# Attention's last four heads: values with queries on partitions, and region copies moved from ScalarE to VectorE

### What is the reference?

```python
logits = jnp.einsum('bqhd,bkhd->bhqk', q, k) * scale
w = jax.nn.softmax(logits, axis=-1)
attn = jnp.einsum('bhqk,bkhd->bqhd', w, v)
attn = attn.reshape(b, n, N_HEADS * HEAD_DIM)
return attn @ Wout + bout
...
x = x + jnp.tanh(g_xattn[1]) * attention(_layernorm(x), ctx_1024, ...)
x = x + jnp.tanh(g_ffn[1]) * experts(_layernorm(x), ...)
```

### Which lines change?

The last set of heads (28 to 31) is no longer computed as rows of region 3. Its exponentials are now the weights (128x128) and `v_ones` is streamed (32 columns), so queries come out on partitions, in a bank of their own, without a transpose. It is split in two calls, `last_values(0)` and `last_values(1)`. The rows of region 3 that belong to the last set are still copied and transposed, and not used. VectorE makes all region copies, ScalarE makes none. VectorE divides the second half of the heads in three parts instead of one: 8 heads, 4 heads, and the 4 heads of the new bank.

```diff
-            def region_rows(start, end):
-                act.wait_ge(pv_done, 2 * end)
-                ch.then(act.activation(o_rows[:, start:end, :],
-                                       O_BANKS[start][:, 0:(end - start) * T].rearrange("p (r l) -> p r l", l=T),
-                                       ACT.Copy), o_copied)
...
-                if m == HALF_TURN:
-                    region_rows(0, 2)
-            for region in (2, 3):
-                region_rows(region, region + 1)
...
+            def region_rows(start, end, sets):
+                dve.wait_ge(pv_done, sets)
+                ch.then(dve.tensor_copy(o_rows[:, start:end, :],
+                                        O_BANKS[start][:, 0:(end - start) * T].rearrange("p (r l) -> p r l", l=T)), o_copied)
+
+            region_rows(0, 2, 4)
             dve.wait_ge(bias_ready, 1)
...
-            for half in range(2):
-                if half:
-                    dve.wait_ge(x_b_turned, 1)
-                    ch.then(dve.tensor_copy(x_bt[:, :, :], XB_BANK[:, 0:HALVES * T].rearrange("p (e l) -> p e l", e=HALVES)))
-                dve.wait_ge(o_turned, half + 1)
-                heads = slice(half * NH // 2, (half + 1) * NH // 2)
-                o_half = OT_BANKS[half][:, 0:2 * T].rearrange("p (h c) -> p h c", h=NH // 2)
-                ch.then(dve.reciprocal(recip[:, heads], o_half[:, :, HD]))
-                ch.behind()
-                ch.then(dve.tensor_tensor(attn[:, heads, :], o_half[:, :, 0:HD],
-                                          recip[:, heads].unsqueeze(2).broadcast_to([P, NH // 2, HD]), ALU.mult), attn_ready)
+            region_rows(2, 3, 6)
+            region_rows(3, 4, 7)
+
+            def normed(of, heads, done=None):
+                ch.then(dve.reciprocal(recip[:, heads], of[:, :, HD]))
+                ch.behind()
+                ch.then(dve.tensor_tensor(attn[:, heads, :], of[:, :, 0:HD],
+                                          recip[:, heads].unsqueeze(2).broadcast_to([P, of.shape[1], HD]), ALU.mult), done)
+
+            o_half = [to[:, 0:2 * T].rearrange("p (h c) -> p h c", h=NH // 2) for to in OT_BANKS]
+            dve.wait_ge(o_turned, 1)
+            normed(o_half[0], slice(0, NH // 2), attn_ready)
+            dve.wait_ge(x_b_turned, 1)
+            ch.then(dve.tensor_copy(x_bt[:, :, :], XB_BANK[:, 0:HALVES * T].rearrange("p (e l) -> p e l", e=HALVES)))
+            dve.wait_ge(o_turned, 2)
+            normed(o_half[1][:, 0:8, :], slice(16, 24))
+            normed(o_half[1][:, 8:15:2, :], slice(24, 31, 2))
+            dve.wait_ge(pv_done, SETS)
+            normed(LAST_BANK.rearrange("p (s r c) -> p s r c", s=4, r=2)[:, :, 1, :], slice(25, 32, 2), attn_ready)
...
             def values(g):
...
-                if g == SETS - 1:
-                    for turn in range(2):
-                        pe.wait_ge(exp_done, 2 * g + 1 + turn)
-                        for kt in range(2):
-                            for s in range(2):
-                                last = head_values(g, 2 * turn + s, kt)
...
+            def last_values(turn):
+
+                pe.wait_ge(o_copied, 1)
+                pe.wait_ge(exp_done, PAIRS - 1 + turn)
+                for s in range(2 * turn, 2 * turn + 2):
                     for kt in range(2):
-                        for s in range(4):
-                            last = head_values(g, s, kt)
-                last.then_inc(pv_done, 1)
+                        last = pe.matmul(LAST_BANK[:, s * BLOCK:(s + 1) * BLOCK], p_exp[:, (PAIRS - 2 + turn) % EXP_RING, s % 2, kt, :],
+                                         v_ones[:, kt, NH - 4 + s, :], start=(kt == 0), stop=(kt == 1))
+                if turn:
+                    last.then_inc(pv_done, 1)
...
             for r in range(2):
                 rows_turned(r)
-            values(SETS - 1)
+            last_values(0)
             rows_b_turned()
             rows_turned(2)
             attn_turn(0)
+            last_values(1)
             rows_turned(3)
             out_product_turned(0)
             attn_turn(1)
```

More of the change, by code:

```diff
@@ L293, in program @@
         S1_BANKS, S2_BANKS, MT_BANK, O_BANKS = bank[0:3], (bank[4], bank[5], bank[6]), bank[7], (bank[3], bank[3], bank[7], bank[1])
-        MT_BANKS_DVE, OT_BANKS, AT_BANKS, Z_BANK, ZT_BANKS, XB_BANK = (bank[7], bank[1], bank[2]), (bank[5], bank[6]), (bank[0], bank[4]), bank[0], (bank[5], bank[7]), bank[2]
+        MT_BANKS_DVE, OT_BANKS, AT_BANKS, Z_BANK, ZT_BANKS, XB_BANK, LAST_BANK = (bank[7], bank[1], bank[2]), (bank[5], bank[6]), (bank[0], bank[4]), bank[0], (bank[5], bank[7]), bank[2], bank[3][:, 0:T]
         K_BANK, V_BANK, Q_MEAN_BANK, ROT_BANK = bank[6], bank[2], bank[0], bank[2]
@@ L327, in program @@
         QUERIES_AT = {0: 3, 2: 4, 3: 5, 4: 6, 6: 7}
-        HALF_TURN = PAIRS - 3
         def group_heads(j):
@@ L1342, in head_values @@
                                  v_ones[:, kt, 4 * g + s, :], p_exp[:, (2 * g + s // 2) % EXP_RING, s % 2, kt, :],
-                                 start=(g in FIRST_IN_BANK and kt == 0), stop=(g % 2 == 1 and kt == 1),
+                                 start=(g in FIRST_IN_BANK and kt == 0), stop=((g % 2 == 1 or g == SETS - 2) and kt == 1),
                                  skip_group_check=True)
@@ L1349, in values @@
                     pe.wait_ge(q_copied, 8)
-                if g == SETS - 1:
-                    for turn in range(2):
-                        pe.wait_ge(exp_done, 2 * g + 1 + turn)
-                        for kt in range(2):
-                            for s in range(2):
-                                last = head_values(g, 2 * turn + s, kt)
-                else:
-                    pe.wait_ge(exp_done, 2 * g + 2)
+                pe.wait_ge(exp_done, 2 * g + 2)
+                for kt in range(2):
+                    for s in range(4):
+                        last = head_values(g, s, kt)
+                last.then_inc(pv_done, 1)
[3 more added lines that the diff above has]
+                for s in range(2 * turn, 2 * turn + 2):
                     for kt in range(2):
-                        for s in range(4):
-                            last = head_values(g, s, kt)
-                last.then_inc(pv_done, 1)
+                        last = pe.matmul(LAST_BANK[:, s * BLOCK:(s + 1) * BLOCK], p_exp[:, (PAIRS - 2 + turn) % EXP_RING, s % 2, kt, :],
+                                         v_ones[:, kt, NH - 4 + s, :], start=(kt == 0), stop=(kt == 1))
+                if turn:
+                    last.then_inc(pv_done, 1)
             def rows_turned(r):
@@ L1374, in attn_turn @@
                 pe.wait_ge(max_done, PAIRS)
-                pe.wait_ge(exp_done, PAIRS)
+                if half:
+                    pe.wait_ge(exp_done, PAIRS)
                 pe.transpose(AT_BANKS[half][:, 0:T],
```

### What did one profiled run look like?

One profiled execution on the slowest core, in us unless ns is written; L12 is line 12 of the kernel. 1 busy time (PEld: TensorE's weight loads), 2 busy tenths in 40 slices (PEclk: granted clock), 3 DMA queues, 4 the chain that ended last, 5 costly groups with the idle time before them and its releaser, 6 DMA issues.

```text
span 108.5 us, 2235 instructions; the slowest of 8 cores (106.6 to 108.5 us)
## 1 busy us (share of the span) xinstructions
PE 101.4 (93%) x797; PEld 68.8 (63%) x797; DVE 69.6 (64%) x174; ACT 71.4 (66%) x156; POOL 46.4 (43%) x87
## 2 busy tenths in 40 slices
PE   5899989999999999999999998898899999999990
PEld 2468433568889765676769853556676675558870
DVE  1099899928999628997651148399889448743201
ACT  4477989399998067797859641789997723533310
POOL 6396569986999960694000005556420000000000
PEclk9999999599999999999999999999999999999999
DMA  2899999999999999811355400000000000000001
GB/s 37 249 138 281 272 299 333 332 305 315 270 345 354 304 322 318 302 44 37 108 139 145 145 12 0 0 6 0 0 6 0 6 0 0 3 0 0 0 3 48
DMA packets 5691, 14.86 MB, mean 137 GB/s; under 512 B 736, under 2 KB 2528, under 8 KB 5608
## 3 DMA queue, kind: packets, MB, share of 16 engines
q1 hardware_dynamic: 5680, 14.72, 44.7%
HBM read 14.20 MB, written 0.52 MB: 136 GB/s over the span
## 4 chain that ended last, share of the span: by engine, by line
PE 68%; ACT 13%; DVE 10%; DMA 3%; issue 2%; POOL 0%; DVEq 0%; POOLq 0%
PE bank L1235 17%; PE bank L1257 11%; ACT bank L599 5%; PE bank L1052 5%; PE bank L1196 4%; PE bank L1341 3%; DMA firsts<-in_first 3%; PE bank L1118 3%; PE bank L1246 3%; PE bank L1302 3%; PE bank L1095 2%; PE bank L1331 2%; PE bank L1133 2%; ACT room L701 2%; PE bank L1292 2%
## 5 line engine op out<-in xcount | busy, mean ns | idle before, releaser
L1235 PE MATMUL bank<-w_gu,xnt 128*128 128x384 f32 (+4 forms) x80 | 25.2, 461 | 0.1
L1235 PEld LDWEIGHTS bank<-w_gu,xnt 128*128 128x128 f32 x80 | 14.7, 189 | 8.1 <-issue 0.8
L960 DVE SCALAR_TENSOR_TENSOR experts_room<-experts_room,weight,bank 128x176 f32<-128x176 f32 (+9 forms) x25 | 7.7, 355 | 10.4 <-ACT experts_room L658 10.3
L1052 PE MATMUL bank<-warm 128*128 128x512 bf16 x43 | 12.8, 426 | 1.2 <-DVE mean_of L754 1.2
L1257 PE MATMUL bank<-w_down,experts_room 128*128 128x256 f32 (+1 forms) x56 | 13.6, 381 | 0.0
L989 DVE TENSOR_REDUCE mx<-bank 128x2 f32<-128x512 f32 x16 | 9.9, 682 | 2.6 <-PE bank L1302 2.6
L658 ACT ACTIVATE experts_room<-bank,rstd_m 128x384 f32<-128x384 f32 (+2 forms) x10 | 5.5, 553 | 9.2 <-PE bank L1235 9.2
L1257 PEld LDWEIGHTS bank<-w_down,experts_room 128*128 128x128 f32 (+1 forms) x56 | 9.9, 190 | 1.3 <-issue 0.3
L828 DVE TENSOR_TENSOR_SCAN room<-bank,room 128x512 f32<-128x512 f32 x8 | 9.4, 1214 | 0.4 <-ACT bank L599 0.4
L599 ACT ACTIVATE bank<-delta,a_neg 128x127 f32<-128x127 f32 x32 | 9.7, 364 | 0.0
L478 POOL TENSOR_TENSOR room<-room,experts_room 128x512 f32<-128x512 f32 x7 | 8.7, 1274 | 1.2 <-DVE room L828 1.0
(11 more groups left out here) (227 smaller groups left out, 188.8 us busy)
## 6 DMA issues: line engine op xcount, KB each, us to landing
w_gu<-in_gu SPq DMA_DIRECT2D x6, 768.0 KB, 14.5
w_down<-in_down SPq DMA_DIRECT2D x8, 384.0 KB, 14.7
k_stack<-scratch SPq DMA_DIRECT2D x9, 128.0 KB
w_gu<-in_gu SPq DMA_DIRECT2D x1, 777.0 KB, 9.9
w_gu<-in_gu SPq DMA_DIRECT2D x1, 776.0 KB, 15.9
w_down<-in_down SPq DMA_DIRECT2D x2, 256.0 KB, 18.8
w_gu<-in_gu SPq DMA_DIRECT2D x1, 512.0 KB, 15.2
kvs<-in_kv SPq DMA_DIRECT2D x1, 384.0 KB, 5.9
```

Source lines behind the costliest of these rows:

```text
L1052: pe.matmul(spare[:, 0:FILL], warm[:, 0:P], warm[:, 0:FILL], start=True, stop=True)
L1235: last = pe.matmul(banks[c % 2][:, 0:cols.stop - cols.start], xnt[:, e, :], w[:, e, cols], start=(e == 0), stop=(e == 1))
```

### How long did it take before?

| | before |
|---|---|
| median of 3 runs | 110.26 us (110.24 to 110.63) |
| profiled execution, its own time | 110.34 us |
| span of its slowest core (core 1) | 108.5 us |
| spans of the eight cores | 106.6 to 108.5 us |
| TensorE matmul busy | 101.4 us (93%) |
| VectorE busy | 69.6 us (64%) |
| ScalarE busy | 71.4 us (66%) |
| chain that ended last, by engine | PE 68%, ACT 13%, DVE 10% |

### What did the forecast say?

TensorE was taken to set the pace: 1.4 us more for weight loads, then pairs of 1.2 instead of 0.55 on VectorE, partly hidden before, moved the second attention transpose from 88.31 to near 90.0, about 1.65 us: 111.9 us, range 110.9 to 112.8.

### What happened to the run time?

The kernel now needs 1.1% more time.

The changed kernel took 111.2 us (median of 6 runs, 110.82 to 111.81) against 110.25 us before (6 runs). The ratio is 1.0113 with a 95% interval of 1.0081 to 1.0144: it is slower by 0.9 to 1.6 us, and the two medians differ by 0.95 us.

What follows compares the result with a forecast made beforehand.

Steps and rivals of the forecast that it cites:

- Direction and mechanism, TensorE: Last four heads' values: 128-column weight loads set the pace, ahead of the last transpose in TensorE's order; chance of slower 0.84.
- The step that was mis-sized, TensorE: Last values' 16 passes: 0.125 us a load, 2.0 us in all, 1.4 more than before.
- The narrow pairs, VectorE: Division after the last transpose: three reciprocal and multiply pairs at 0.4 us each, 1.2 instead of 0.55.
- The hiding that wasn't: Before, the output product's first half (0.71 us) hid VectorE's pair; second attention transpose at 88.31, pairs now end near 90.0.
- A misread row and a term that wasn't written: Last transpose of value rows ends near 88.5 instead of 87.13; VectorE's pairs, 1.2 us, then end near 90.0.
- ScalarE: ScalarE's three copies of regions are removed; none of them stands on the chain of waits.
- The other side: Last values' passes cost 0.036 us, nothing added on TensorE, ScalarE freed: 0.5 us earlier, 109.75 us; chance of faster 0.07.

### Why was the prediction right, and what it mis-sized?

The main cause: the last four heads' exponentials became weights of 128 columns, and their 16 loads stand, in TensorE's order, ahead of the last transpose of value rows, for which VectorE waits. Two groups of 0.81 us took the place of one of 0.59 us, and the transpose's result reached VectorE 0.91 us later: 0.22 from the first group, 0.81 from the second, less 0.12 that the two transposes behind the first group took less. With half of these passes left out the stretch between the last scores and the next experts shrank by 0.73 of the added 1.41 us. The rest is VectorE: three reciprocal and multiply pairs took 1.10 us where one took 0.58, and with these three pairs alone, the values in the old form, the stretch grew by 0.51 us. 0.91 and 0.52, less 0.02, make the 1.41 us by which the stretch grew; the kernel's time rose by 0.9 to 1.6 us, from 110.25 to 111.2.

- *Direction and mechanism, TensorE.* The forecast said that the weight loads, not the streaming, would set the pace, and that all of it stands on the path. Both held, the second but for the 0.12 us above: halving the streamed columns left a group at 0.80 us against 0.81, and halving the passes brought it to 0.37 or 0.38. No run changed the width of the weights alone, so a fixed time of each such pass isn't told apart from the load of its 128 columns. The Trainium skill, "TensorE: Matmul & The Clock Gate", section "LDWEIGHTS (loading the stationary operand)", says that a load's time goes with its columns, at columns/1.2 ns, whatever the rows; for 128 columns that is an estimate of 107 ns. The trace agrees: 0.81 us over eight passes is 0.10 us each, and from four passes to eight a group grew by 0.43 or 0.44 us, 0.11 for each pass.
- *The step that was mis-sized, TensorE.* The forecast took 0.125 us a load, 2.0 us for 16, 1.4 more than before. It measured 0.10 each, 1.62 in all, 1.03 more by the two groups, and 0.91 at the first reciprocal. The 0.125 was busy time over count: 1.0 us for eight loads of the output product, in two bursts of four. The loads of a burst overlap, each lasts 190 ns in the trace, and the last of each burst adds its tail to the busy time. Spacing within a burst is what a longer burst repeats: (0.52 - 0.19) / 3 = 0.11 us, from the 0.52 us of such a burst before the change.
- *The narrow pairs, VectorE.* The forecast had 1.2 us for three pairs, 0.65 more than one; measured were 1.10, and 0.52 more. The single instructions show why narrow ones are hardly cheaper: the multiply took 291 ns with 128 elements, 225 with 64 and 192 with 32, so about 1.03 ns an element and 0.16 us whatever its size. The Trainium skill, "VectorE: DVE Perf Modes", section "The TRN2 errata — SBUF-src ops pay a fixed extra latency per instruction", gives (N+151)/0.96 ns for an fp32 `tensor_tensor` addition of N elements. The trace of this multiply, which reads one operand from PSUM, agrees: the estimate by that formula is 291, 224 and 191 ns.
- *The hiding that wasn't.* The forecast said that before, the first half of the output product hid VectorE's pair, and put the second attention transpose at 88.31, its place in the chain, although VectorE had been done at 88.01 and the timeline has this transpose from 88.15. That granted about 0.3 us of slack to the longer division. With three pairs and the values in the old form the stretch grew by 0.51 us out of 0.52, so there was none worth the name: before, ScalarE began to copy the transposed attention 0.45 us after VectorE's last multiply, and after the change 0.42.
- *A misread row and a term that wasn't written.* The forecast took the piece at 87.02 of the chain before for the last transpose of value rows. It was the third region's; the piece behind it was the attention's first half. The fourth region's transpose wasn't on the chain; it ran from 87.07 to 87.39, and VectorE's first reciprocal followed at 87.43, straight behind another copy of VectorE (87.06 to 87.48). The forecast also went from a transpose at 88.5 and 1.2 us of pairs to 90.0, which holds 0.3 us that it didn't name. As much lay before between the end of the piece that it took for that transpose, 87.13, and the first reciprocal, 87.43.
- *The errors offset in part.* TensorE was taken 0.49 us too high and VectorE 0.13 too high, and the supposed slack took off 0.3 to 0.4. So 1.65 us came out where the stretch shows 1.41 and the time 0.95 by the medians or 1.25 by the ratio. That the time came within 0.7 us of the forecast owes something to this offset, and so to luck.
- *ScalarE.* That ScalarE's copies of the regions were off the path held. With the copies alone moved to VectorE the kernel took 110.09 us, ratio 1.0011 (0.9985 to 1.0037), and the stretch stayed at 5.09 us.
- *The other side.* The faster ending, 0.5 us earlier, needed passes with 32 streamed columns to cost 0.036 us like the old ones. They didn't: in the old form, with weights of 32 columns that go to four groups of the output's partitions in turn, 16 passes with 128 streamed columns took 0.59 us, and in the new one 16 passes with 32 columns took 1.62. The product streams a quarter of the columns and takes nearly three times as long. Which part of the old form's pace is its narrow weights and which its four groups isn't shown. Nor did the end come earlier with ScalarE freed: with the copies alone moved the stretch was the same.

### What carries over to other kernels?

A matrix product turned round, so that its output comes out in the wanted layout, can save a transpose and a copy. Here it saved neither, as the region's other four heads still needed both, and the wide operand became the weights: 16 passes at 0.10 us in place of 16 at 0.036. Look at which side is wide, and at what the swap really removes, before swapping. Put work that only the last consumer needs behind the instruction that another engine waits for: with the same instructions, the last transpose ahead of the second group of values gave back 0.74 of 1.41 us. And short instructions at the end of a chain of dependence (here a multiply kept 0.16 us whatever its size) shouldn't be cut in parts, unless a part can start earlier.

### What did the runs show of the hardware that was not expected?

In one profile TensorE's clock fell on three cores in the stretch itself. This was the kernel whose last four heads stream 16 columns instead of 32. Granted clock by windows, core 0 of that kernel (busy time of each engine; the clock stands behind POOL):

```profile
87.00:88.00 1.00, 0.55 (x5) 0.36 (x4) 0.79 (x5) 0.00 (x0) 0.00 (x0) 1.00 0.00 0
88.00:89.00 1.00, 0.70 (x3) 0.51 (x3) 0.21 (x2) 0.28 (x1) 0.00 (x0) 0.72 0.00 0
89.00:90.00 1.00, 1.00 (x6) 0.95 (x5) 0.00 (x0) 0.00 (x0) 0.00 (x0) 0.50 0.00 0
90.00:91.00 1.00, 1.00 (x4) 0.86 (x4) 0.70 (x2) 0.00 (x0) 0.00 (x0) 0.50 0.00 0
91.00:92.00 1.00, 1.00 (x3) 0.61 (x2) 0.67 (x2) 0.00 (x0) 0.00 (x0) 0.57 0.00 0
92.00:93.00 1.00, 1.00 (x4) 0.57 (x3) 0.88 (x4) 0.48 (x2) 0.00 (x0) 1.00 0.00 0
```

TensorE was idle for 0.75 us before the second attention transpose. The clock then went from 1.00 to 0.50, that is from 2.4 to 1.2 GHz, and came back between 91 and 92 us, with TensorE fully busy meanwhile. The matmuls on 128x257 show what this costs (core 0, then core 0 of the change at full clock):

```profile
88.47 1.07 PE L1404 MATMUL bank<-w_out,late 128*128 128x257 f32 x2
```

```profile
89.24 0.60 PE L1404 MATMUL bank<-w_out,late 128*128 128x257 f32 x2
```

It cost core 0 about 1.0 us: its stretch was 7.52 instead of 6.49 us. Cores 0, 5 and 6 of that execution had a clock below 0.9 between 87 and 90 us; the other five had 1.00 with the same instructions and the same wait. In the two profiles of the change, with a wait of 0.74 or 0.75 us, no core of sixteen lost its clock there.

The kernel before has such a fall too, elsewhere and without this wait (core 1; the figures stand as in the windows above):

```profile
19.00:20.00 1.00, 1.00 (x7) 0.18 (x8) 1.00 (x5) 0.90 (x2) 1.00 (x2) 0.50 0.94 326
...
22.00:23.00 1.00, 1.00 (x11) 0.48 (x13) 0.00 (x0) 0.86 (x3) 0.60 (x2) 1.00 1.10 359
```

Each of the eight profiles has one to four cores with a mean clock of 0.984 or so, and each of these cores has half clock once: near 17 to 22 us in all but cores 0, 5 and 6 here, which had it at 87 to 92 us instead. On core 1 of the kernel before it cost about 1 us as well: its span was 108.5 us, those of the other seven cores 106.6 to 107.6. So a drop of this kind isn't the change's doing, and the wait for VectorE's pairs isn't shown to cause it. What decides which cores fall, and where, isn't shown by these runs.
